# K's norms on 16 rows, V Wo in batches behind the q projections, late weight chunks split earlier

**Profile.** The page is one execution under the profiler, slowest core; times in us unless marked ns, Lnnn a source line. Parts: engine busy times, 40 slices in busy tenths (PEclk is TensorE's granted clock), DMA queues, the critical chain, the costliest instruction groups (busy, mean ns, idle before and its releaser), DMA issues.

```text
span 756.6 us, 17932 instructions
## 1 busy us (share of the span) xinstructions
PE 572.3 (76%) x6556; PEld 516.8 (68%) x6556; DVE 563.2 (74%) x1064; ACT 390.5 (52%) x606; POOL 423.1 (56%) x382
## 2 busy tenths in 40 slices
PE   5858689999999661589882455405999999999990
PEld 4637689898898550477661344305999999999990
DVE  2982569999998858488753677686888888888860
ACT  1753437777786540598760466730535444453540
POOL 7574368888988632765513887344254544545331
PEclk9977689999999975699988577656999999999996
DMA  8301001212212222699674233152133232333322
GB/s 278 105 4 29 29 2 36 66 42 71 65 44 71 71 81 79 179 278 269 199 219 146 78 100 89 36 167 57 30 45 56 45 53 49 48 54 44 44 22 22
DMA packets 38757, 64.36 MB, mean 85 GB/s; under 512 B 7665, under 2 KB 28786, under 8 KB 38418
## 3 DMA queue, kind: packets, MB, share of 16 engines
q1 hardware_dynamic: 27442, 42.71, 17.9%
q0 software_dynamic: 11232, 20.50, 14.1%
HBM read 45.74 MB, written 17.45 MB: 84 GB/s over the span
## 4 chain that ended last, share of the span: by engine, by line
PE 46%; DVE 23%; issue 8%; ACT 7%; POOL 7%; DMA 7%; DVEq 0%; SPq 0%; ACTq 0%; POOLq 0%
PE banks L1271 43%; DMA sorted_y<-slot_region 3%; POOL wb_region L596 2%; PE banks L1470 2%; DVE w_region L938 1%; DVE heads L930 1%; DVE w_region L943 1%; ACT w_region L707 1%; DMA out<-slot_region,lg 1%; POOL slot_region L564 1%; DVE w_region L1092 1%; DVE slot_region L1164 1%; DVE w_region L866 1%; POOL rv L503 1%; ACT w_region L683 1%
## 5 line engine op out<-in xcount | busy, mean ns | idle before, releaser
L1271 PE MATMUL banks<-w_region 128*128 128x128 f16 (+5 forms) x1948 | 175.5, 252 | 31.9 <-POOL w_region L555 12.1
L1271 PEld LDWEIGHTS banks<-w_region 128*128 128x128 f16 (+1 forms) x1948 | 161.5, 126 | 41.1 <-POOL w_region L555 12.4
L1271 PE MATMUL banks<-w_region,wb_region 128*128 (+1 forms) x1000 | 121.8, 278 | 10.9 <-DMA wb_region<-wk 6.8
L609 POOL DMA_INDIRECT out<-slot_region,lg x39 | 65.1, 1670 | 116.1 <-ACT slot_region L810 109.4
L1271 PEld LDWEIGHTS banks<-w_region,wb_region 128*128 128x128 f16 (+1 forms) x1000 | 101.1, 106 | 22.4 <-issue 7.4
L1271 PE MATMUL banks<-slot_region,staging 128*128 128x128 f16 x1872 | 112.7, 221 | 0.8 <-DVE staging L1137 0.7
L774 ACT ACTIVATE wb_region<-wb_region 128x1024 f32<-128x1024 f32 x39 | 41.3, 1058 | 133.0 <-DVE wb_region L1146 133.0
L1271 PEld LDWEIGHTS banks<-slot_region,staging 128*128 128x128 f16 x1872 | 107.9, 99 | 1.2 <-issue 1.2
L1137 DVE COPY staging<-w_region 128x2048 f16 x78 | 59.2, 761 | 35.9 <-PE banks L1271 35.2
L1271 PE MATMUL banks<-wb_region,w_region 128*128 (+1 forms) x344 | 54.8, 310 | 20.9 <-DVE slot_region L1164 11.2
L564 POOL DMA_INDIRECT slot_region<-normed_rows,index x46 | 47.4, 1030 | 33.0 <-PE banks L1470 19.7
(11 more groups left out here) (238 smaller groups left out, 1158.8 us busy)
## 6 DMA issues: line engine op xcount, KB each, us to landing
staging<-w_t SPq DMA_DIRECT2D x24, 512.0 KB, 4.9
sorted_y<-slot_region SPq DMA_DIRECT2D x23, 256.0 KB, 5.8
w_region<-w_t SPq DMA_DIRECT2D x8, 512.0 KB, 5.6
x_res<-x SPq DMA_DIRECT2D x4, 512.0 KB, 9.7
staging<-w_in SPq DMA_DIRECT2D x4, 512.0 KB, 3.6
normed_rows<-w_region SPq DMA_DIRECT2D x16, 128.0 KB, 1.7
staging<-w_out SPq DMA_DIRECT2D x4, 512.0 KB, 3.6
gated_rows<-wb_region SPq DMA_DIRECT2D x16, 128.0 KB, 2.4
```

Of the source, the lines that this page charges most:

```text
L609: g.indirect_dma_start(out=out, out_offset=bass.IndirectOffsetOnAxis(ap=back[:, j:j + 1], axis=0), in_=m.y[:, j % m.YB, 0, :], in_offset=N ...
L1271: return t.matmul(o, a, b, start=start, stop=stop)
```

**Timings so far.**

| | before |
|---|---|
| median of 3 runs | 760.09 us (755.12 to 760.15) |
| profiled execution: time, span | 758.33 us, 756.6 us |
| busy PE, DVE, ACT, POOL | 572.3, 563.2, 390.5, 423.1 us |
| 0 to 21.4 us: PE busy, granted clock | 11.61 us, 0.92 |
| 21.4 to 45.0 us: PE busy, granted clock | 18.11 us, 0.97 |
| 45.0 to 62.2 us: PE busy, granted clock | 10.84 us, 0.74 |
| 62.2 to 75.2 us: PE busy, granted clock | 10.66 us, 0.61 |
| 75.2 to 120 us: PE busy, granted clock | 36.48 us, 0.77 |
| late chunks' subtraction on POOL (L479): starts, each | 488.69 (two), 496.80, 500.51 us; 2.12 us |
| 486 to 516 us (routing of the second layer): PE, DVE busy | 3.03, 26.70 us |

**Reference program.**

```python
q = rmsnorm(einsum('bqd,dhe->bqhe', layernorm(x), Wq), scale_q) / 8
k = rmsnorm(einsum('bkd,dhe->bkhe', ctx, Wk), scale_k)
v = einsum('bkd,dhe->bkhe', ctx, Wv)
x = x + einsum('bqhe,hed->bqd', softmax(q k^T) v, Wo) + bo
x = x + moe0(layernorm(x))          # 8 experts, top 2, hidden 256
h = layernorm(x)
x = x + h @ W[:, :256].T + mean(ctx, rows) @ W[:, 256:].T + b
out = moe1(h2 = layernorm(x)) + x   # 8 experts, top 2, hidden 1024
```

**Change tried.** K and V are projected in groups of three head pairs into one PSUM bank each. The sums of squares are accumulated by `head_sum` onto 16 rows, one per head; the Newton steps run on 16 x 154 values, and a matmul with `head_spread` copies the result to the 64 rows of each head. The V Wo tiles are made in five batches of four: one ahead of the pipeline, four behind the q projections of steps 1 to 4; ScalarE casts and VectorE subtracts two tiles at a time, where GpSimd subtracted one. The context's mean moves to step 4. `split_lo` of chunk 0 and of the late chunks goes from GpSimd to VectorE, and the late chunks are split right behind the first expert layer instead of behind the linear stage. Loads change order: the first tokens and Wv come ahead of the scales.

```diff
@@ loads (SyncE)
 load(ctx_s, ...); load(wk_s, ...)
+load(X[:, 0:q4, :], xv[:, 0:q4, :], "x_loaded0")
+load(wv_s, wv.rearrange("(c p) n -> p c n", p=P), "wv_loaded")
+stage(0)
+stage(1)
+load(wo_s, wo.rearrange("(j p) n -> p j n", p=P), "wo_loaded")
 for h in range(2):
     load(sks[...], scale_q/scale_k, "scales_loaded")
-load(wv_s, ...); load(cw2, ...); load(X[:, 0:q4, :], ...); stage(0); stage(1); load(wo_s, ...)
...
 load(moes[1].b2, b2.partition_broadcast(P), "b2_loaded1")
+for k in range(NCH - LATE + 2, NCH):
+    stage(k)
 for i in range(NT):
     keep_rows(ln3, i)
-for k in range(NCH - LATE + 2, NCH):
-    stage(k)
@@ which chunks GpSimd subtracts
-    return k not in WITH_SLOTS and (k % 2 == 0 or k >= NCH - LATE)
+    return 0 < k < WITH_SLOTS.start and k % 2 == 0
@@ GpSimd
-def vw_lo(n):
-    pool.wait_ge(sem("vw_hi"), n + 1)
-    g.tensor_tensor(vw[:, n // KC, n % KC, 1, :], vwf[:, n % 4, :], vw[:, n // KC, n % KC, 0, :],
-                    ALU.subtract).then_inc(sem("vw_ready"), 1)
...
-for k in range(NCH - LATE, NCH):
-    split_lo(k)
 slot_rows(1)
@@ ScalarE
 def vw_hi(n):
-    act.wait_ge(sem("vw_done"), n + 1)
-    if n >= 4:
-        act.wait_ge(sem("vw_ready"), n - 3)
-    s_.activation(vwf[:, n % 4, :], bank[6 + n % 2][:, 0:D], ACT.Copy, scale=WS)
-    s_.activation(vw[:, n // KC, n % KC, 0, :], bank[6 + n % 2][:, 0:D], ACT.Copy, scale=WS)...
+    act.wait_ge(sem("vw_done"), n + 2)
+    b, c = divmod(n, KC)
+    s_.activation(vw[:, b, c:c + 2, 0, :], vw_pair(n), ACT.Copy, scale=WS).then_inc(sem("vw_hi"), 1)
...
 act.wait_ge(sem("y_ready"), made(0, NSLOTS[0]))
+for k in range(NCH - LATE, NCH - LATE + 2):
+    split_hi(k)
 for s in range(NT + 7):
+    if 0 <= s - 2 < 2:
+        split_hi(NCH - LATE + s)
...
-for k in range(NCH - LATE, NCH):
-    split_hi(k)
 route(1)
@@ VectorE
-kv = pb[1][:, 0:NP * NB * L]
-half_n = NP * NB * L // 2
-dve.wait_ge(sem("k_ms"), NP)
-for part in range(2):
-    kp = kv[:, part * half_n:(part + 1) * half_n]
-    ...                       # seed and 3 Newton steps on 128 x 616
-v.scalar_tensor_tensor(out=pb[0][:, 0:NS], in0=pb[0][:, 0:NS], scalar=sks[:, 3:4], in1=kv, ...)
+kp, y, t = (k_heads[0:NH, n, :] for n in range(3))
+dve.wait_ge(sem("k_ssq"), 1)
+link(v.tensor_scalar(kp, kq_ps, 1.0 / DH, RMS_EPS, ALU.mult, ALU.add))
+link(v.tensor_scalar(y.bitcast(I32), kp.bitcast(I32), -0.5, float(RSQRT_SEED), ALU.mult, ALU.add))
+for n in range(3):
+    link(v.tensor_tensor(t, y, y, ALU.mult))
+    link(v.scalar_tensor_tensor(out=t, in0=t, scalar=-0.5, in1=kp, op0=ALU.mult, op1=ALU.mult))
+    ins = v.scalar_tensor_tensor(out=y, in0=t, scalar=1.5, in1=y, op0=ALU.add, op1=ALU.mult)
+    ...                       # the last one: .then_inc(sem("k_rstd"), 1)
+def k_norm():                 # step 0, behind split_lo(0), split_lo(1) and norm_lo(ln0, 0)
+    ...                       # kf = kf * scale * PSUM banks 3 to 5 (the spread norms), two operations
+def vw_lo(n):                 # step s, behind q_lo(s - 2): the two pairs of batch s - 1
+    dve.wait_ge(sem("vw_hi"), n // 2 + 1)
+    b, c = divmod(n, KC)
+    w = vw[:, b, c:c + 2]
+    v.scalar_tensor_tensor(out=w[:, :, 1, :], in0=vw_pair(n), scalar=WS, in1=w[:, :, 0, :], op0=ALU.mult,
+                           op1=ALU.subtract).then_inc(sem("vw_ready"), 1)
...
 slots_of_first()
+for k in range(NCH - LATE, NCH - LATE + 2):
+    split_lo(k)
...
+    if 0 <= s - 2 < 2:        # in the linear stage
+        split_lo(NCH - LATE + s)
@@ TensorE
+projected(k_home, wk_s, "k_done")
+for j in range(NP):
+    if j % 3 == 0:
+        pe.wait_ge(sem("k_sq"), j // 3 + 1)
+    last = mm(kq_ps, head_sum[:, j, :], ksq[:, j, :], j == 0, j == NP - 1)
+last.then_inc(sem("k_ssq"), 1)
 pe.wait_ge(sem("wv_loaded"), 16)
+projected(v_home, wv_s, "vt_done")
+pe.wait_ge(sem("k_copied"), len(trios))
+pe.wait_ge(sem("spread_ready"), 1)
+pe.wait_ge(sem("k_rstd"), 1)
+for j in range(NP):
+    last = mm(trio_ps(k_home, j), head_spread[:, j, :], k_heads[0:NH, 1, :], True, True)
+last.then_inc(sem("k_spread"), 1)
...
-for n in range(VW_FIRST):
+for n in vw_batch(0):
     v_wo(n)
 for s in range(NT + 9):
...
-    for n in range(VW_FIRST + VW_STEP * s, min(NB * KC, VW_FIRST + VW_STEP * (s + 1))):
-        v_wo(n)
     if 0 <= s - 1 < NT:
         q_proj(s - 1)
+    if s >= 1:
+        for n in vw_batch(s):
+            v_wo(n)
+    if s == VW_STEPS - 1:
+        mean_linear()
```

More of the change, by code:

```diff
@@ L87, in build @@
     NEG = -3.0e38
-    VW_FIRST = 12
     VW_STEP = 4
+    VW_STEPS = NB * math.ceil(L * NH / P) // VW_STEP
     with ExitStack() as ctx:
@@ L124, in build @@
         pb2, at = carve(W1R, at, [KC * P], F32)
-        vwf, at = carve(W1R, at, [4, D], F32)
+        at += 4 * D * 4
         onehot0, _ = carve(W1R, 32768, [2 * NT, P], F16)
@@ L153, in build @@
         ident_f, at = carve(W2R, at, [P], F32)
-        heads2, at = carve(W2R, at, [P], F32)
+        head_sum, at = carve(W2R, at, [NP, NH], F32)
         assert at <= 65536
@@ L157, in build @@
         kf = pb[0][:, 0:NP * NB * L].rearrange("p (j c) -> p j c", j=NP)
-        k_tmp, _ = carve(W2R, pth_at, [2, NP * NB * L // 2], F32)
+        k_heads, _ = carve(W2R, pth_at, [3, NB * L], F32)
         ksq = pb[1][:, 0:NP * NB * L].rearrange("p (j c) -> p j c", j=NP)
+        head_spread = pb2[0:NH, 0:NP * P].rearrange("h (j f) -> h j f", j=NP)
         ident_h = sb("ident_h", [P, P], F16)
@@ L299, in build, with trio_ps, vw_pair, vw_batch @@
         o_ps = bank[0][:, 0:D]
+        kq_ps = bank[0][0:NH, 0:NB * L]
+        trios = [range(j, min(j + 3, NP)) for j in range(0, NP, 3)]
+        def trio_ps(home, j):
+            return home[j // 3][:, j % 3 * PW:(j % 3 + 1) * PW]
+        k_home, v_home = (bank[3], bank[4], bank[5]), (bank[1], bank[2], bank[6])
+        def vw_pair(n):
+            return bank[6 + n // 2 % 2].rearrange("p (a d) -> p a d", d=D)
+        def vw_batch(k):
+            return range(VW_STEP * k, VW_STEP * (k + 1)) if 0 <= k < VW_STEPS else ()
         c_ps = [bank[6][:, 0:D], bank[7][:, 0:D]]
@@ L362, in stage @@
                 sp.dma_start(dst, src).then_inc(loaded, 16)
+            q4 = NT // 4
+            xv = x.rearrange("(t p) d -> p t d", p=P)
             load(ctx_s, ctx_t.rearrange("(c p) n -> p c n", p=P), "ctx_loaded")
             load(wk_s, wk.rearrange("(c p) n -> p c n", p=P), "wk_loaded")
+            load(X[:, 0:q4, :], xv[:, 0:q4, :], "x_loaded0")
[3 more added lines that the diff above has]
+            load(wo_s, wo.rearrange("(j p) n -> p j n", p=P), "wo_loaded")
             for h in range(2):
@@ L368, in _ @@
                 load(sks[h * DH:(h + 1) * DH, 1:2], scale_k.rearrange("(e o) -> e o", o=1), "scales_loaded")
-            load(wv_s, wv.rearrange("(c p) n -> p c n", p=P), "wv_loaded")
+            sp.wait_ge(sem("bo_zeroed"), 1)
+            load(bo_row[NS % P:NS % P + 1, :], bo.rearrange("(o n) -> o n", o=1), "bo_loaded")
             load(cw2, cw2_t.rearrange("(c p) n -> p c n", p=P), "cw2_loaded")
[L371 to L376, removed]
             for b in range(NB):
                 load(cb_s[:, b, :], cb.partition_broadcast(P), "cb_loaded")
-            sp.wait_ge(sem("bo_zeroed"), 1)
-            load(bo_row[NS % P:NS % P + 1, :], bo.rearrange("(o n) -> o n", o=1), "bo_loaded")
             for g in range(1, 4):
@@ L446, in _ @@
             link(g.memset(neghalf[:, :], -0.5))
-            link(g.memset(heads2, 0.0))
-            link(g.memset(heads2[0:DH, 0:DH], 1.0))
-            g.memset(heads2[DH:P, DH:P], 1.0).then_inc(sem("heads_ready"), 1)
+            flat = head_sum.rearrange("p j h -> p (j h)")
+            link(g.memset(flat, 0.0))
+            link(g.memset(flat[0:DH, 0:NP * NH:NH + 2], 1.0))
+            g.memset(flat[DH:P, 1:NP * NH:NH + 2], 1.0).then_inc(sem("heads_ready"), 1)
             pool.wait_ge(sem("heads_ready"), 1)
             g.memset(zt, 0.0).then_inc(sem("zt_zeroed"), 1)
-            g.memset(kbh, 0.0)
-            g.memset(kbl, 0.0)
+            spread = pb2[0:NH, 0:NP * P]
+            link(g.memset(spread, 1.0))
+            link(g.affine_select(out=spread, in_=spread, compare_op=ALU.is_ge, fill=0.0, base=0,
+                                 pattern=[[1, NP * P]], channel_multiplier=-DH))
+            g.affine_select(out=spread, in_=spread, compare_op=ALU.is_ge, fill=0.0, base=DH - 1,
+                            pattern=[[-1, NP * P]], channel_multiplier=DH).then_inc(sem("spread_ready"), 1)
+            for t in (ident_h[:, :], ident_f):
+                link(g.memset(t, 0.0))
+                link(g.affine_select(out=t, in_=t, compare_op=ALU.not_equal, fill=1.0, base=0,
+                                     pattern=[[-1, P]], channel_multiplier=1))
             g.memset(bo_row, 0.0).then_inc(sem("bo_zeroed"), 1)
@@ L457, in _ @@
             g.memset(pb2[:, NS:NS + 1], PS)
[L458 to L462, removed]
+            g.memset(pb01[:, :, NS:NS + 1], PS)
             link(g.memset(ones[:, :], 1.0))
@@ L527, in norm_weights @@
```

(158 more changed lines are left out.)

**Estimate beforehand.** It took one chain at the start, VectorE normalising K with TensorE waiting, as setting the order, TensorE's own path afterwards. Gains of 13 + 8 + 7 - 1 = 27 us take 760 to 733 us, range 724 to 746.

**Outcome.** Run time went down by 5.2%.

| | before | after |
|---|---|---|
| median of 4 runs | 758.42 us (755.12 to 760.15) | 717.62 us (713.43 to 719.04) |
| ratio after/before | | 0.9475, 95% interval 0.9434 to 0.9516 |
| profiled execution: time, span | 758.33, 756.6 us | 713.43, 711.7 us |
| busy PE, DVE, ACT, POOL | 572.3, 563.2, 390.5, 423.1 us | 554.1, 546.3, 375.3, 390.3 us |

The direction was right; the gain was half as large again as forecast. The profiled execution of after is its fastest run, so the two spans differ by 44.9 us where the medians differ by 40.8.

The account below looks back on a forecast made before the run.

Parts of the forecast that it names:

- The norms hide under the V projection: At the start: eleven Newton operations on 16 rows of 154 columns, about 3.7 us, hidden under the V projection.
- TensorE's path (K, sums, V, spreading, four tiles): At the start: TensorE's work becomes the path, ending near 41 us; scores begin near 51 us, 13 us earlier.
- The fill: Pipeline filling: V Wo tiles in cast gaps bring faster matmuls, about 11 us a step instead of 13.9; three steps save 8.
- The clock staying low: In the fill: strongest way to no gain or loss; a step takes 19 us instead of 13.9, time ends near 763.
- The routing of the second layer: Behind the first layer: four VectorE operations held by GpSimd's late-chunk subtractions, 2.15 us against 0.29, about 7 us saved.
- 1 us lost in the linear stage: The late chunks' splits move into the wait for gathered rows; 1 us allowed for them there.
- Nothing behind overlaps, so the gains add: Over the whole kernel: the separate gains sum fully, 13 + 8 + 7 - 1 = 27 us.

**Why the gain was 41 us and not 27.**

The main cause of the measured outcome: the wide Newton steps of K's norms and most of the V Wo tiles left the path ahead of the first scores, which begin 26.8 us earlier, and the tiles, put into TensorE's gaps, keep its clock up while the pipeline fills (8.0 us). With the Newton steps alone put back on 128 rows the kernel took 730.0 us, with the V Wo tiles alone put back ahead of the pipeline 743.1 us, with the late chunks alone put back 722.0 us, against 717.6. The three losses, 12.4, 25.5 and 4.4 us, add up to 42.3, close to the whole gain of 40.8. That does not show that the parts are independent: no two were put back together, and at the start alone the norms (12.6 us) and the tiles (16.8) add up to 29.4, more than the 26.8 gained.

Some parts were never put back alone. K's sums of squares are ready at 15.0 us instead of 20.3, with K projected in groups of three head pairs and the loads in another order. And in the kernel before, the 616-column Newton operations took 0.81 us until GpSimd began to subtract V Wo tiles beside them (30.1 to 43.7 us), and 1.16 us, ten of eighteen, from then on, as its chain of waits shows; with the wide steps put back into the changed kernel, where GpSimd does nothing there, all eighteen took 0.81. So taking the tiles' subtraction off GpSimd helped the norms too, by about 3.5 us (an estimate: ten times 0.35).

```profile
28.80 0.81 DVE w_region L864
...
32.51 1.16 DVE w_region L864
```

1. **The norms hide under the V projection: right.** The Newton operations took 0.31 us each (one 0.24); all eleven are over at 18.7 us, while V is projected until 19.5.

2. **TensorE's path (K, sums, V, spreading, four tiles) ends near 41 us and scores begin near 51: this step failed, above all by size.** TensorE was done with this work at 25.0 us, after 18.3 us at a granted clock of 1.00, where the forecast allowed 34 from the same start at 6.7 us; the scores began at 37.7 us. The prediction gives no working for its 41 us. It comes out near 40 if each of the 48 products of K, sums, V and spreading is taken at four records of 0.15 us (28.8 us) and the tiles at 20 records of 0.24 us (4.8 us), and the text ahead of the prediction does say that a float32 matmul is recorded as four passes. That is wrong: the trace has two records for each product (K: 16 products, 32 records; V: 32 records in 4.48 us, 0.14 us each), and 14 for the four tiles. Nor was TensorE the path to its end: from 18.4 us on the chain of waits ran through ScalarE and VectorE, whose split of two weight chunks put the product with K off to 24.6 us, and the spreading and the four tiles lay beside it. Instead of 13 us the start gave 26.8 in this trace. That is nearly the whole miss: with 26.8 in place of 13 the sum is 26.8 + 8 + 7 - 1 = 41 us, 719 us from 760. That the sum meets the measured median this closely is in part luck: in the trace with the late chunks put back, whose code is the same up to there, the scores began at 39.5 us.

3. **The fill: with the tiles in the cast gaps the matmuls run faster, three steps of 11 us, 8 us saved: right in sum and mechanism.** The steps took 9.2, 10.0 and 14.1 us (the last with the matmuls of the context's mean), 33.3 together instead of 41.3; that the sum of three such unequal steps is that of three steps of 11 is luck. The same 88 matmuls took 5.9 us at a granted clock of 1.00, and 10.5 at 0.62 before. With the tiles taken out of the gaps again they took 10.5 us, at 0.62. The clock staying low, which the prediction named as the way to a loss, did not happen: even with the Newton steps put back, when TensorE worked only 2.2 of 18 us ahead of the q projection, the clock was 1.00 in the first step of the fill, after 8.6 us of work without a gap.

4. **The routing of the second layer, 7 us, by taking GpSimd's subtractions of the late weight chunks away from it: right.** It went from 28.1 to 20.9 us, and back to 27.8 with the chunks put back. A VectorE operation of 0.29 us takes 2.15 when GpSimd subtracts a chunk beside it. The Trainium skill, GPSIMD Engine Reference, section "1. Specifications", says that GpSimd shares its SBUF interfaces with VectorE and collides with VectorE instructions of two SBUF inputs or in a two-port mode. The traces agree in part: the held 128x128 operations have two SBUF inputs, and a reduction of one input beside the same subtraction took 0.29 us; but an operation of 128x8 values with one input was held as well (1.98 us), and no run shows in which mode it ran.

5. **1 us lost in the linear stage, where the late chunks are now split: 1.9.** From the end of the first layer's last output to the second routing it is 83.9 us instead of 82.0, and 82.2 with the chunks put back. It remains a good trade against the 7.2 us of the routing.

6. **"Nothing behind overlaps, so the gains add": right.** The 35.0 us gained at the first attention sum are 36.1 at the first routing. The 2.6 us more in the first expert layer are likely not the change's: from its row index to its last output it took 100.5 us before, and 97.8, 98.3, 99.8 and 99.6 in the four traces of the changed kernel and its variants, which have the same code there. With one trace of the kernel before this is not shown, and what makes the stretch vary was not tried.

**What to carry to other kernels.**

When work leaves the path, price what becomes the path as carefully as what leaves: read the duration and the number of records of the same operand type from the trace, since a path at the start priced at 34 us, where it took 18.3, hid half of the start's gain here. Independent matmuls that are needed later are worth more in TensorE's gaps than in one block ahead: here they cost 16.8 us ahead, and in the gaps the steps became shorter, 9 to 10 us instead of 14, because the full clock stayed. And keep GpSimd's wide two-input operations away from stretches where a chain of short VectorE operations is the path: each one cost the chain 1.5 to 1.9 us here, of its own 2.1.

**What the runs showed of the hardware.**

- A float32 matmul shows as two records, each about as long as two float16 ones of its width: 32 records of 154 columns took 4.48 us, 0.14 us each, while 48 float16 products of 128 columns took 2.8 us in a step at full clock, 58 ns each, or 70 ns scaled to 154 columns (an estimate). The Trainium skill, FP8 and Floating Point Precision, section "TensorE Precision Notes", says that true float32 takes four passes through the array; the time agrees with that, the count of records does not show it.
- The granted clock falls in the middle of a running pipeline: with all tiles ahead TensorE was busy 18.6 of 20.7 us at 0.92, and two stretches later, in steps with 10.9 of 14.0 us busy, it was 0.62; with the tiles in the gaps (9.2 of 9.2 us busy) it was 1.00.
- GpSimd's subtraction of 128x1024 values (2.1 us) holds even an 8-column VectorE operation with one input: 1.98 us, instead of 0.17 in the changed kernel. The held operation ends with the subtraction: the one began at 462.31 and ended at 464.29 us, the other ran from 462.13 to 464.27.
